# Gathers of a deformable convolution without their landing waits, each followed by a small clear on GpSimd

### What does this kernel compute?

```python
x = x + conv3x3_grouped(_gn(x), W, b)            # 8 groups, output shuffled
h = relu(bn(conv1x1(_gn(x), conv1_w)))           # 512 -> 128 channels
offset = conv3x3(h, off_w, off_b)                # 9 taps x (dy, dx) for each pixel
# deformable 3x3: for each pixel and tap, 4 neighbours of a fractional position
val = v00 * wy0 * wx0 + v01 * wy0 * wx1 + v10 * wy1 * wx0 + v11 * wy1 * wx1
out = einsum('bckhw,ock->bohw', val, w)          # 128 -> 128 channels
x = x + relu(bn(conv1x1(bn(out), conv2_w)))      # 128 -> 512 channels
```

### Which lines change?

A gather no longer waits for the gather four before it. Ahead of each chunk GpSimd waits instead for its own clears of the chunks up to c-2. Behind each gather it clears a [128, 64] f32 column of a scratch tile of eight such columns; nothing reads it, and GpSimd goes on without waiting for the clear just issued. All other waits stay.

```diff
+        spacer = sb("spacer", [128, 2, PER, 64], f32)
...
+        spaced = sem("spaced")
...
                     pool.wait_ge(val_done, count(CHUNKS, t, c - RING + 1))
                     pool.sem_inc(pool_passed, 1)
+                    pool.wait_ge(spaced, count(PER * CHUNKS, t, PER * (c - 1)))
+                    pool.sem_inc(pool_passed, 1)
                     for i in range(PER):
-                        pool.wait_ge(gathered[(c - 1) % RING][i], landed(t, c - 1))
-                        pool.sem_inc(pool_passed, 1)
                         if i == 1:
...
                         ).then_inc(gathered[c % RING][i], 16)
+                        nc.gpsimd.memset(spacer[:, c % 2, i, :], 0.0).then_inc(spaced, 1)
```

### What did one profiled run look like?

The page is one execution under the profiler, slowest core; times in us unless marked ns, Lnnn a source line. Parts: engine busy times, 40 slices in busy tenths (PEclk is TensorE's granted clock), DMA queues, the critical chain, the costliest instruction groups (busy, mean ns, idle before and its releaser), DMA issues.

```text
span 2125.3 us, 33732 instructions
## 1 busy us (share of the span) xinstructions
PE 1719.2 (81%) x10144; PEld 957.5 (45%) x10144; DVE 1436.3 (68%) x3450; ACT 969.5 (46%) x1475; POOL 1234.9 (58%) x1159
## 2 busy tenths in 40 slices
PE   2998887987988788888788889789888987987545
PEld 1554453544545454454444445454444544453322
DVE  4347776676777677576766767677676767767554
ACT  5554544454554545355354545445454443532212
POOL 0026666566665666666565566655656666666674
PEclk9998998999999999899899999989999999998776
DMA  6035656667665666766566666766766566676765
GB/s 191 1 133 155 217 175 215 193 192 233 214 208 171 217 207 196 224 191 224 170 214 211 204 219 176 225 184 205 219 211 212 175 223 185 187 220 176 240 203 158
DMA packets 142466, 413.05 MB, mean 194 GB/s; under 512 B 24518, under 2 KB 25030, under 8 KB 142150
## 3 DMA queue, kind: packets, MB, share of 16 engines
q0 software_dynamic: 92160, 302.06, 48.6%
q1 hardware_dynamic: 49814, 106.27, 13.6%
q10 hardware_dynamic: 304, 2.44, 0.5%
HBM read 339.37 MB, written 71.30 MB: 193 GB/s over the span
## 4 chain that ended last, share of the span: by engine, by line
PE 39%; DMA 22%; issue 18%; DVE 8%; POOL 8%; another core or an unknown queue 2%; ACT 2%; POOLq 1%; ACTq 0%; DVEq 0%
DMA sb_rows<-table,sb_ridx 21%; PE bank L743 16%; POOL sb_rows L324 8%; PE bank L757 7%; PE bank L725 7%; DVE sb_val L549 3%; PE bank L716 2%; PE bank L810 2%; PE bank L732 2%; DVE sb_rows L541 2%; PE bank L832 2%; DVE sb_xs L590 1%; PE bank L775 1%; DMA sb_diff<-w_off 1%
## 5 line engine op out<-in xcount | busy, mean ns | idle before, releaser
L324 POOL DMA_INDIRECT sb_rows<-table,sb_ridx x1152 | 1232.8, 1070 | 849.3 <-issue 432.9
L541 DVE SCALAR_TENSOR_TENSOR sb_rows<-sb_rows,sb_frac 128x256 f32<-128x256 f32 x1152 | 527.6, 483 | 540.1 <-DMA sb_rows<-table,sb_ridx 497.2
L743 PE MATMUL bank<-sb_split,sb_wg 128*128 128x512 f16 x2304 | 593.5, 406 | 15.7 <-issue 10.8
L757 PE MATMUL bank<-sb_fold_sb,sb_conv_sb 128*64 128x64 f32 x4096 | 272.2, 291 | 199.5 <-DVE sb_xs L590 148.4
L743 PEld LDWEIGHTS bank<-sb_split,sb_wg 128*128 128x128 f16 x2304 | 231.1, 103 | 338.3 <-issue 132.6
L757 PEld LDWEIGHTS bank<-sb_fold_sb,sb_conv_sb 128*64 128x64 f32 x4096 | 251.4, 207 | 235.0 <-issue 210.7
L372 ACT ACTIVATE sb_conv_sb<-bank,sb_bias 128x512 f32<-128x512 f32 x256 | 175.5, 686 | 388.5 <-PE bank L743 223.7
L725 PE MATMUL bank<-sb_valT,sb_wd 128*128 128x512 f32 x576 | 342.8, 680 | 1.0 <-issue 0.8
L549 DVE SCALAR_TENSOR_TENSOR sb_val<-sb_rows,sb_frac 128x128 f32<-128x128 f32 x1152 | 328.6, 348 | 15.4 <-remote 0.2
L354 ACT ACTIVATE sb_valT<-bank 128x512 f32<-128x512 f32 x288 | 170.6, 593 | 345.1 <-PE bank L716 161.9
L716 PE MATMUL bank<-sb_eye_sb,sb_val 128*128 128x128 f32 x1152 | 189.3, 289 | 101.7 <-DVE sb_val L549 62.4
(11 more groups left out here) (76 smaller groups left out, 1027.6 us busy)
## 6 DMA issues: line engine op xcount, KB each, us to landing
table<-sb_table_sb SPq DMA_DIRECT2D x144, 256.0 KB
sb_xs<-x SPq DMA_DIRECT2D x64, 512.0 KB
out<-sb_res SPq DMA_DIRECT2D x128, 256.0 KB
sb_rows<-table,sb_ridx POOLq DMA_INDIRECT x1152
sb_rows<-w_group ACTq DMA_DIRECT2D x2, 1152.0 KB, 14.6
sb_wd<-w_def SPq DMA_DIRECT2D x1, 576.0 KB
sb_w<-w_in SPq DMA_DIRECT2D x1, 256.0 KB
sb_w<-w_out SPq DMA_DIRECT2D x1, 256.0 KB
```

The costliest lines, as they stand in the source:

```text
L324: pool.indirect_dma_start(out=rows[:, (c % RING) * PER + i, :], out_offset=None, in_=tables[u % 2], in_offset=bass.IndirectOffsetOnAxis(ap ...
L541: op = nc.vector.scalar_tensor_tensor(r[:, 0:2 * CH], r[:, 2 * CH:4 * CH], frac[:, parity, half * PER + i, k, 0:1], r[:, 0:2 * CH], ALU.mu ...
L743: op = nc.tensor.matmul(pair_ps[half][:, :], wg[:, g, k, :], plane(split1[:, g, :], ky + half * HROWS, kx, HROWS), start=k == 0, stop=k == ...
L757: op = nc.tensor.matmul(shuf_ps[64 * e:64 * e + 64, jj * GIN:(jj + 1) * GIN], conv_sb[:, (2 * q + e) % 3, j:j + COLS * (GIN - 1) + 1:COLS] ...
```

### How long did it take before?

| | before |
|---|---|
| time, median of 3 runs | 2142.44 us (2136.34 to 2150.23) |
| profiled execution | 2127.17 us, span 2125.3 us |
| PE busy | 1719.2 us (81%) |
| DVE busy | 1436.3 us (68%) |
| ACT busy | 969.5 us (46%) |
| POOL busy | 1234.9 us (58%) |
| the gathers' DMA queue | 92160 packets, 302.06 MB, 48.6% of 16 engines |
| granted TensorE clock | 0.911 |

### What did the forecast say?

The prediction took the gathers and what hangs on them to share the end with TensorE. A gain of 25 to 40 us less 15 to 30 us for clears gave about 10 us off 2142: 2132 us, range 2085 to 2180.

### What happened to the run time?

Change in run time: +2.7%.

| | before | after |
|---|---|---|
| time, median of 10 runs each | 2133.34 us | 2193.66 us |
| ratio, 95% interval | | 1.0273 (1.0241 to 1.0305) |
| span of the profiled execution | 2125.3 us | 2207.9 us |
| granted TensorE clock | 0.911 | 0.890 |

What follows compares the result with a forecast made beforehand.

Steps and rivals of the forecast that it cites:

- The gain from earlier gathers: GpSimd's gathers without landing waits: half of 100 to 160 us as earlier data, half of that in the end, 25 to 40 us.
- a chain that passes through landings twice in 12 us: Chain of waits repeatedly reads GpSimd, landing, VectorE, TensorE, with landings of 3.54 and 5.08 us; next gathers could start sooner.
- slack that would absorb the clears: GpSimd's 202.5 us of waits for the deformable product, said to absorb most of the clears' 115 to 230 us.
- The cost of the clears: 1152 clears on GpSimd, 0.1 to 0.2 us each, 115 to 230 us in all; 15 to 30 us left after absorption.
- the floor of a chunk: GpSimd's least time for a chunk: from 5.0 us to 5.4 to 5.8 us with clears, against 6.8 us on average.
- TensorE's side: TensorE, busy 81% of the span, takes over, so only half of the 50 to 80 us of earlier data is gained.
- The strongest way to the other side: Clears take 0.4 us with gap, gathers lengthen one another, GpSimd paces at 6.6 us a chunk: 2185 us; no separate chance.

### Why was the prediction wrong?

The forecast was 2132 us, 10 us less than the 2142 us then known, in a range of 2085 to 2180 us. The kernel takes 2193.66 us against 2133.34 us, 2.7% more.

**The main cause of the outcome** is that the waits for landings did a second job: they kept GpSimd from issuing gathers too fast while TensorE builds a table. From chunk 12 on, while the next image's table is built, they held GpSimd to 5.7 to 6.6 us a chunk. Without them the steps from chunk 12 to 15 take 5.2, 5.2 and 5.8 us, and then TensorE's transposes for the table are signalled late and ScalarE stands, for 6 to 11 us in 12 of 16 images (in 2 before); GpSimd, which waits for TensorE's products, loses 5.5 us in the step from chunk 15 to 16 (11.8 us, 6.3 us before). With the landing waits put back in the last seven chunks alone, and the clears left in, the kernel took 2137.99 us, 1.0023 of the kernel before; with them put back in the other eleven alone it took 2183.89 us, 1.0224 of it. The waits are one way to hold the pace and not the only one: with no landing wait at all, but two more short clears behind each gather of the seven chunks, it took 2150.13 us, 1.0075 of the kernel before. ScalarE's idle time ahead of the fourth copies follows: 40.4 us before, 113.3 us after, 38.3 us with the waits in the seven chunks, 107.3 us with them in the other eleven, 52.2 us with the two more clears.

**The gain from earlier gathers** (25 to 40 us, from some 100 to 160 us of GpSimd's waits) was the step that failed first. GpSimd did stop waiting for landings, and waited longer for TensorE's product instead, 303.8 us in place of 202.5 us; VectorE's wait for gathered rows went from 497.2 to 527.3 us. Even with the stall mended, by landing waits in the seven late chunks alone, no gain is clear of the noise: 1.0023 of the time before, where clears with all the landing waits gave 1.0042, intervals that overlap. The place with the longest landing waits, 3.0 us an image at chunk 10, shows where it went: without them the steps from chunk 9 to 12 took 6.4, 7.2 and 14.6 us in place of 7.5, 6.7 and 13.0 us, and GpSimd waited for TensorE's product instead. The prediction argued from a chain that passes through landings twice in 12 us. The next wait of the same loop, for the product four chunks back, stood behind the landing wait, and was counted only as slack that would absorb the clears.

**The cost of the clears** (15 to 30 us) had the right mechanism and was sized too high: 9.6 us measured. A clear took 167 ns, inside the estimate of 0.1 to 0.2 us. But the gap of 0.30 us between two gathers became one of 0.16 us, so that a gather came every 1.28 us in place of 1.25 us, and the floor of a chunk was 5.2 us (5.1 us with the clears left out as well) and not 5.4 to 5.8 us. Added to the kernel before alone, the clears cost 9.6 us, the medians' difference, or 0.42% (0.26 to 0.59%).

**TensorE's side** was the step that was missing, and the one that decided the outcome. The sum took TensorE as what gives part of a gain back, never as what a faster run of gathers could hold up. This term stood at nothing; by the runs it was worth the step from 1.0023 to 1.0273, 2.5% or some 53 us. The strongest way to the other side was priced at 2185 us, close to the measured time, but by gathers that lengthen one another and a GpSimd at 6.6 us a chunk, which is under the 6.8 us that a chunk took on average before and so gives no loss by itself. That the number came near was luck. The opposite happened: GpSimd ran faster, and the gathers of chunks 13 to 15 landed some 2.5 to 3.0 us after their issue, sooner than the 3.2 to 3.7 us before.

**What the landings are.** In the quiet chunks 0 to 5 a gather of 256 KB lands 2.4 to 2.6 us after GpSimd has issued it, worked out from the rows of its issue and its semaphore, in both kernels. The Trainium skill's page "DMA: Bandwidth & Descriptors", section "Anatomy of one DMA — SWDGE (gpsimd) path", fits 2.0 us plus the bytes over 436e3, setup and completion included, to a DMA issued by GpSimd, which as an estimate is 2.6 us here. The trace agrees if the time is counted from the end of the issue; from the start of GpSimd's instruction, 0.95 us earlier, it is 3.4 to 3.5 us. At a gather every 1.25 us that means about three in flight, so that the cap of four was seldom reached in those chunks, and there was little to gain by lifting it.

**What stays open** is how the faster run of gathers makes TensorE's results late. It isn't a late store or a full table buffer: the semaphore that ends ScalarE's long waits is raised by TensorE's transposes alone, and with five buffers in place of three and no landing waits the fourth copy still stood for 10.82 us, with its buffer free since the image before, and the kernel took 1.0173 of the time before. It isn't the amount of GpSimd's own work, since more clears made it better. The loading of instructions is an unlikely cause: the longest of these waits, 10.9 us until 1421.96 us, has no recorded packet of the queues that load them. It isn't the DMA engines' mean load, which in one such stretch was 0.68 (0.76 in the ten microseconds of the stall) against 0.79 and 0.84 in two of before. With a single stop for each image, ahead of chunk 14, the step from chunk 15 to 16 was 5.3 us and no image had a long wait, but the stop cost much of what it saved (1.0192 of the time before), so whether the length of the run or its pace matters wasn't told apart.

### What carries over to other kernels?

A wait that looks redundant can be what paces a producer. Before it is taken out, work out from the trace how fast the producer runs without it and in which stage, and what else the critical engines do in that stage; then take it out stage by stage, for here seven chunks of eighteen carried the loss, as near as the runs tell. Before counting a removed wait as a gain, look for the next wait of the same loop, and compare the time to landing with the spacing of the issues: a cap that is rarely reached has little to give.

### What did the runs show of the hardware that was not expected?

- A small clear behind a gather on GpSimd costs the gathers' period 0.03 us: 167 ns of its own, of which the gap between two gathers takes in 0.14 us (0.30 us without it, 0.16 us with it). Three clears behind a gather overlap: they start 0.05 us apart and take 0.13, 0.13 and 0.17 us, and the gather's period goes from 1.28 to 1.37 us.
- In the stage where the table is built, a gather every 1.28 us went with 1.0273 of the time before, and one every 1.37 us with 1.0075.
- TensorE's records can end long before their result is seen. In the stall the four transposes of a tile are recorded by 1149.3 us, their semaphore is raised at 1158.53 us, and the ScalarE register instruction that carries the wait for it (line 440, which works out the count for the next wait, the store's) ran at 1158.55 us, as the chain of the profile after shows:

```profile
1147.97 10.56 another core or an unknown queue
1158.55 0.04 ACTq L440
...
1158.63 0.61 ACT sb_table_sb L441
```

  The ends of matmuls are modelled in this profile, so that the records alone don't say whether TensorE was still at work. Late results are not new with the change: ScalarE's copies of the first layer's convolutions (L372 before, L375 after) have 100.1 us of such remote waits before and 100.6 us after. New is their length in the table's build. The granted clock was 0.76 over the 25 us around it, against 1.00 in the two stretches of before: from 1151.8 us on it was granted at 1.2 GHz in place of 2.4 GHz, 2.0 us after TensorE's last record before the stall had ended.
